# A gated cross-attention block with routed experts: one drain of GpSimd left out

## The chip, the cores and the metric

The kernel runs on one core of a Trainium2 chip. The metric is the device time of one execution in microseconds (us), as the median of several executions. One execution was also taken by the hardware profiler. The engines are PE (TensorE), with PEld for its weight loads, DVE (VectorE), ACT (ScalarE), POOL (GpSimd) and SP (SyncE, which here only issues transfers).

## What is computed

The input `x` holds 64 sequences of 128 tokens of 128 features, 8192 tokens in all. A gated cross-attention comes first, then a gated feed-forward stage in which every token goes through a shared expert and through the one of 8 experts that its router picks.

```python
x = x + tanh(g_xattn[0]) * xattn(layernorm(x), ctx, ctx, W_out, b_out)
x = x + tanh(g_ffn[0])   * ffn(layernorm(x), ...)
# ffn(h):
normed = layernorm(h, ln_w, ln_b)
logits = xf @ router_w                       # xf: the tokens of normed
top_idx, top_score = argmax(logits), sigmoid(max(logits))
# for each expert e, with w = top_score where top_idx == e, else 0
routed += (silu((xf * w) @ gate_w[e]) * ((xf * w) @ up_w[e])) @ down_w[e]
shared  = (silu(xf @ sh_gate) * (xf @ sh_up)) @ sh_down
ffn     = h + routed + shared
```

## The kernel before

Every engine has its program written out by hand, and semaphores alone order the engines among each other. There are two halves.

In the first half the sequences are worked off in 16 groups of 4 (8 pairs of groups): attention, the layer norms, the shared expert and the router's choice. Each token leaves it as a row of 258 floats: the normalised token, the part of the result that is known already, the router's score and the token's number. GpSimd writes these rows into a DRAM tensor `sorted_rows`, sorted by expert: `scatter(g)`, line 418, issues four indirect transfers for a group (one per 128 tokens), 64 in all. The last 24 of them (groups 10 to 15) stand at lines 449 to 453 and after the first drain of line 437.

In the second half the sorted rows are worked off in 71 tiles of 128 tokens, two to a pair, so that there are 36 pairs, numbered 0 to 35 (the last has one tile). SP loads a pair's rows into `srow` (line 322, a ring of 8 pairs). PE transposes them (line 1432), multiplies by gate and up weights (line 1457), transposes the product (line 1472) and multiplies by the down weights (line 1484). DVE ends a pair with `result(n)`: line 1182 copies the token numbers to `res_token`, and line 1183 adds the product and the known part into `res` (which lies in `gate_up`, so the profile calls it gate_up) and raises `t_res`. GpSimd's `store(n)`, line 462, waits for `t_res` to reach n + 1 and issues one indirect transfer per tile that puts its rows where they belong in `out`, 71 in all. `res` is a ring of 8 pairs: `result(n)` waits until `store(n - 8)` has landed. SP loads the rows of pair n as soon as `result(n - 8)` is done; the rows of pairs 12 and up also wait until all 64 scatters have landed.

GpSimd works its program off strictly in order. It has three `pool.drain()`, after which nothing more of its program starts until what it issued before is finished: at line 437 after 40 scatters, at line 456 after the other 24, and at line 469 before the store of pair 20 (`DRAIN_AT`), which is after the first 40 stores. 31 stores follow it. No other engine waits for a drain.

Of the kernel before, what the change touches and what calls it, by code (L numbers as in the profile page):

```python
# [25 lines left out]
def flamingo_kernel(nc, x, ctx_in, g_xattn, g_ffn, w_out, b_out, ln_w, ln_b, router_w,  # L26
                    gate_w, up_w, down_w, sh_gate, sh_up, sh_down, out):
    B, S, H = x.shape
    K = ctx_in.shape[1]
    E, _, I = gate_w.shape  # L30
    assert S == P and H == P and K < P and B % (GROUP * ROW_RING) == 0 and I == 2 * P
    GROUPS = B // GROUP
# [29 lines left out]
    with ExitStack() as stack:  # L62
# [281 lines left out]
        def _(pool):  # L344
# [107 lines left out]
            for g in range(GROUPS - 4, GROUPS):  # L452
                scatter(g)


            pool.drain()

            def store(n):
                slot = n % PAIR_RING
                pool.wait_ge(t_res, n + 1)  # L460
                for i in range(tiles_of(n)):
                    pool.indirect_dma_start(  # L462
                        out=out_rows, out_offset=bass.IndirectOffsetOnAxis(ap=res_token[:, n % RES_RING, i:i + 1], axis=0),
                        in_=res[:, n % RES_RING, i, :], in_offset=None,
                        bounds_check=TOKENS - 1, oob_is_err=False).then_inc(stored[slot], 16)

            for n in range(TILE_PAIRS):
                if n == DRAIN_AT:
                    pool.drain()
                store(n)  # L470
# [1074 lines left out]
```

## Time and profile before

| | |
|---|---|
| median of 3 executions | 309.34 us (308.67 to 309.59) |
| the profiled execution | 310.74 us |
| its span, first to last instruction | 309.0 us |
| mean granted clock of PE | 0.983 |
| busy: PE / DVE / ACT / POOL | 284.8 / 245.5 / 217.6 / 207.2 us |
| transfers issued by POOL | 64 scatters, 71 stores |

Times in the trace are counted from the start of the span. The profiled execution's own time is 1.74 us above its span and 1.40 us above the median of the others.

### The profile page before, as it was taken

Reading aid. Unit: us, or ns where it says so; the run is one execution under the profiler, and the core shown is the slowest. Engines: PE = TensorE matmul, PEld = TensorE weight load, DVE = VectorE, ACT = ScalarE, POOL = GpSimd, SP = SyncE. Lnnn points to the kernel's source line nnn. Section 1 sums busy time; section 2 is a strip of 40 time slices with the busy share of each in tenths; the row PEclk is TensorE's granted clock in tenths of the full one; section 3 lists DMA queues with packets and bytes.
Section 4 is the critical chain, followed back from the end, with each engine's and each line's share of the span. In section 5 each row is a group of like instructions: output and inputs, shape, how many; then the busy total and the mean of one; then the engine's idle time right before and its main releaser. Section 6 shows DMA issues by size and latency. Waiting matters only on the chain. (4 is left out here: it accounts for less than half of the span.)

```text
span 309.0 us, 7908 instructions
## 1 busy us (share of the span) xinstructions
PE 284.8 (92%) x2071; PEld 252.6 (82%) x2071; DVE 245.5 (79%) x913; ACT 217.6 (70%) x518; POOL 207.2 (67%) x316
## 2 busy tenths in 40 slices
PE   4888899999999999999899998998999999999960
PEld 4777798988989889889788797787988889889850
DVE  3667699799799898996999878988877778778750
ACT  3697887897898778978967985665575665665600
POOL 3242470687887987889875777637777665677773
PEclk9997999999999999999999999999999999999995
DMA  6999131062241252021122665534555444453110
GB/s 144 233 346 240 31 98 34 2 181 81 66 147 69 68 168 71 18 83 39 61 80 63 189 196 177 204 102 137 143 140 141 117 141 121 116 144 110 52 38 8
DMA packets 37451, 35.55 MB, mean 115 GB/s; under 512 B 4870, under 2 KB 33801, under 8 KB 37408
## 3 DMA queue, kind: packets, MB, share of 16 engines
q1 hardware_dynamic: 31776, 22.38, 28.5%
q0 software_dynamic: 5344, 12.66, 11.8%
q8 instruction: 19, 0.31, 0.4%
q14 instruction: 24, 0.20, 0.2%
q10 hardware_dynamic: 288, 0.00, 0.0%
HBM read 21.18 MB, written 14.30 MB: 115 GB/s over the span
## 5 line engine op out<-in xcount | busy, mean ns | idle before, releaser
L462 POOL DMA_INDIRECT out<-gate_up,res_token x71 | 71.1, 1002 | 33.7 <-issue 31.8
L418 POOL DMA_INDIRECT sorted_rows<-rows,pos x64 | 64.1, 1002 | 18.5 <-issue 18.1
L689 ACT ACTIVATE xf_hi<-bank,lnb,lnw 128x256 fp32r<-128x256 f32 (+1 forms) x36 | 20.3, 563 | 39.1 <-PE bank L1432 39.1
L1484 PE MATMUL bank<-down,probsT 128*128 x284 | 38.2, 277 | 1.8 <-DVE gate_up L1183 1.5
L1484 PEld LDWEIGHTS bank<-down,probsT 128*128 128x128 f32 x284 | 34.5, 192 | 3.2 <-issue 3.1
L702 ACT ACTIVATE act_s<-bank,srow 128x256 f32<-128x256 f32 x71 | 33.6, 474 | 3.3 <-PE bank L1457 2.8
L1166 DVE SCALAR_TENSOR_TENSOR n1T<-bank,srow,act_s 128x256 f32<-128x256 f32 x71 | 33.7, 482 | 1.9 <-ACT act_s L702 1.7
L406 POOL TENSOR_SCALAR rows<-x,base_scale,base_bias 128x128 f32<-128x128 f32 x56 | 28.6, 523 | 9.3 <-DVE base_bias L837 5.3
L385 POOL TENSOR_SCALAR n<-x_sb,root,x_bias 128x128 f32<-128x128 f32 x60 | 26.2, 460 | 12.3 <-DVE x_bias L755 12.3
L1457 PE MATMUL bank<-gate_up_lo,xf_hi 128*128 x71 | 31.2, 439 | 0.5 <-issue 0.5
L1344 PE MATMUL bank<-down,hid_s 128*128 128x128 f32 x256 | 31.6, 276 | 0.0
L1344 PEld LDWEIGHTS bank<-down,hid_s 128*128 128x128 f32 x256 | 30.1, 192 | 1.7 <-issue 1.5
L1150 DVE TENSOR_TENSOR xf_lo<-xfT,xf_hi 128x256 fp32r<-128x256 f32 (+1 forms) x36 | 15.2, 421 | 17.3 <-ACT xfT L691 16.7
L1457 PE MATMUL bank<-gate_up_hi,xf_hi 128*128 x71 | 28.1, 396 | 0.0
L1457 PE MATMUL bank<-gate_up_hi,xf_lo 128*128 x71 | 28.0, 395 | 0.0
L395 POOL TENSOR_SCALAR rows<-x,root,z_bias 128x128 f32<-128x128 f32 x28 | 12.5, 460 | 22.2 <-DVE z_bias L826 22.2
L524 ACT ACTIVATE act_s<-bank 128x512 f32<-128x512 f32 x32 | 18.0, 588 | 12.9 <-PE bank L1309 8.1
L1175 DVE COPY probsT<-bank 128x512 f32<-128x512 f32 (+1 forms) x36 | 24.2, 673 | 0.2 <-PE bank L1472 0.2
L853 DVE TENSOR_TENSOR hid_s<-bank,act_s 128x512 f32<-128x512 f32 x32 | 21.1, 680 | 2.4 <-ACT act_s L524 2.3
L1472 PEld LDWEIGHTS bank<-ident,n1T 128*128 128x128 f32 x142 | 17.6, 140 | 5.7 <-issue 0.5
L533 ACT ACTIVATE probs<-bank,neg_max 128x120 f32<-128x120 f32 x64 | 22.0, 366 | 0.0
L1472 PE MATMUL bank<-ident,n1T 128*128 128x128 f32 x142 | 21.5, 273 | 0.4 <-DVE probsT L1175 0.4
(157 smaller groups left out, 736.9 us busy)
## 6 DMA issues: line engine op xcount, KB each, us to landing
srow<-sorted_rows SPq DMA_DIRECT2D x71, 129.0 KB
x_sb<-in_x SPq DMA_DIRECT2D x16, 256.0 KB, 3.9
ctx_sb<-in_ctx SPq DMA_DIRECT2D x16, 240.0 KB, 4.1
sorted_rows<-filling SPq DMA_DIRECT2D x9, 129.0 KB
out<-gate_up,res_token POOLq DMA_INDIRECT x71
gate_up<-in_L_ffn_gate_w SPq DMA_DIRECT2D x1, 1024.0 KB, 8.4
gate_up<-in_L_ffn_up_w SPq DMA_DIRECT2D x1, 1024.0 KB, 10.9
sorted_rows<-rows,pos POOLq DMA_INDIRECT x64, 2.8
```

Source lines behind the costliest of these rows:

```text
L385: last = pool.tensor_scalar(n1[:, h, j, :], x_sb[:, g % X_RING, j, :], root[:, q % 2, t:t + 1], x_bias[:, q % 2, t:t + 1], ALU.mult, ALU.add)
L406: last = pool.tensor_scalar(rows[:, at + j, BASE:BASE + H], x1[:, slot, j, :], base_scale[:, slot, j:j + 1], base_bias[:, slot, j:j + 1], ...
L418: pool.indirect_dma_start(out=scratch, out_offset=bass.IndirectOffsetOnAxis(ap=pos[:, p % 2, t:t + 1], axis=0), in_=rows[:, GROUP * slot + ...
L462: pool.indirect_dma_start(out=out_rows, out_offset=bass.IndirectOffsetOnAxis(ap=res_token[:, n % RES_RING, i:i + 1], axis=0), in_=res[:, n ...
L533: last = act.activation(probs[:, h, j, 0:K], b_attn[g % 4][:, j * K:(j + 1) * K], ACT.Exp, bias=neg_max[:, h, j:j + 1], accum_out=probs[:, ...
L702: act.activation(act_r[:, i], b_gur[h][i][:, 0:I], ACT.Silu, scale=srow[:, slot, i, SCORE:SCORE + 1]).then_inc(t_act, 1)
L1166: dve.scalar_tensor_tensor(hid_r[:, h, i], b_gur[h][i][:, I:2 * I], srow[:, slot, i, SCORE:SCORE + 1], act_r[:, i], ALU.mult, ALU.mult).th ...
L1175: dve.tensor_copy(hidT_r[:, h, 0:tiles, :], b_hT[:, 0:tiles * I].rearrange("p (i m) -> p i m", i=tiles)).then_inc(t_hT, 1)
L1344: last = pe.matmul(zd_bank(g)[:, j * H:(j + 1) * H], hid_s[:, h, m, j * P:(j + 1) * P], down[:, E, m, :], start=(m == 0), stop=(m == CHUNK ...
L1457: last = pe.matmul(b_gur[h][i][:, :], xf[:, h, tile], w[:, bass.ds(experts[i], 1), :].rearrange("p a n -> p (a n)"), start=(k == 0), stop= ...
L1472: last = pe.transpose(b_hT[:, at:at + P], hid_r[:, h, i, m * P:(m + 1) * P], ident[:, :])
L1484: last = pe.matmul(b_dn2[:, i * H:(i + 1) * H], hidT_r[:, h, i, m * P:(m + 1) * P], down[:, bass.ds(experts[i], 1), m, :].rearrange("p a n ...
```

## The change

The drain between the last scatter and the first store is left out. No other instruction of any engine is added, removed or moved; the drains at lines 437 and 469 stay.

```diff
@@ -452,9 +452,6 @@
             for g in range(GROUPS - 4, GROUPS):
                 scatter(g)
 
-
-            pool.drain()
-
             def store(n):
                 slot = n % PAIR_RING
                 pool.wait_ge(t_res, n + 1)
@@ -465,6 +462,7 @@
                         bounds_check=TOKENS - 1, oob_is_err=False).then_inc(stored[slot], 16)
 
             for n in range(TILE_PAIRS):
+
                 if n == DRAIN_AT:
                     pool.drain()
                 store(n)
```

## Rows read from the trace of the kernel before

The timelines give, from the left: start in us, length in us, engine, line, operation, tiles written <- tiles read, shapes, how many instructions (x), and in brackets the engine's idle time before it with what ended it ("issue": nothing that the profile shows). The row of a stretch gives its bounds and length, the busy time of PE, PEld, DVE, ACT and POOL with the number of instructions (x), the granted clock of PE (1.00 is full speed), the mean busy share of the DMA engines, and GB/s.

**Rows 1.** The page: span, busy time by engine, chain that ended last
```profile
span 309.0 us, 7908 instructions
...
PE 284.8 (92%) x2071; PEld 252.6 (82%) x2071; DVE 245.5 (79%) x913; ACT 217.6 (70%) x518; POOL 207.2 (67%) x316
...
POOL out L462 0%
```

**Rows 2.** Busy time by stretch, with count, clock and DMA share
```profile
200.00:205.00 5.00, 4.75 (x32) 4.06 (x32) 3.91 (x10) 2.58 (x6) 0.08 (x1) 1.00 0.43 112
205.00:214.00 9.00, 8.39 (x55) 6.87 (x54) 8.68 (x27) 4.97 (x11) 6.87 (x8) 1.00 0.40 118
...
229.00:260.00 31.00, 31.00 (x212) 27.64 (x211) 24.66 (x64) 19.18 (x42) 21.92 (x22) 1.00 0.48 133
```

**Rows 3.** Timeline of DVE, results of pairs 20, 30, 32 and 35
```profile
259.39 0.16 DVE L1182 COPY res_token<-srow 128x2 int32<-128x2 int32 x1
259.46 0.42 DVE L1183 TENSOR_TENSOR gate_up<-bank,srow 128x256 f32<-128x256 f32 x1
...
289.01 0.42 DVE L1183 TENSOR_TENSOR gate_up<-bank,srow 128x256 f32<-128x256 f32 x1
...
294.81 0.42 DVE L1183 TENSOR_TENSOR gate_up<-bank,srow 128x256 f32<-128x256 f32 x1
...
300.25 0.28 DVE L1183 TENSOR_TENSOR gate_up<-bank,srow 128x128 f32<-128x128 f32 x1
```

**Rows 4.** Timeline of POOL around the drain that stays, and at the end
```profile
259.12 0.98 POOL L462 DMA_INDIRECT out<-gate_up,res_token  x1 [0.30 <-issue]
264.23 0.98 POOL L462 DMA_INDIRECT out<-gate_up,res_token  x1 [4.13 <-issue]
...
296.01 0.98 POOL L462 DMA_INDIRECT out<-gate_up,res_token  x1 [0.58 <-issue]
...
303.71 0.98 POOL L462 DMA_INDIRECT out<-gate_up,res_token  x1 [0.31 <-issue]
```

**Rows 5.** Timeline of DVE, first results of the second half
```profile
198.85 0.42 DVE L1183 TENSOR_TENSOR gate_up<-bank,srow 128x256 f32<-128x256 f32 x1
...
200.96 0.42 DVE L1183 TENSOR_TENSOR gate_up<-bank,srow 128x256 f32<-128x256 f32 x1
...
205.54 0.37 DVE L1182 COPY res_token<-srow 128x2 int32<-128x2 int32 x1
205.62 0.42 DVE L1183 TENSOR_TENSOR gate_up<-bank,srow 128x256 f32<-128x256 f32 x1
...
208.93 0.41 DVE L1183 TENSOR_TENSOR gate_up<-bank,srow 128x256 f32<-128x256 f32 x1
...
226.96 0.42 DVE L1183 TENSOR_TENSOR gate_up<-bank,srow 128x256 f32<-128x256 f32 x1
```

**Rows 6.** Timeline of POOL where it gets in step with the results
```profile
228.17 1.10 POOL L462 DMA_INDIRECT out<-gate_up,res_token  x1 [0.41 <-issue]
...
231.12 1.10 POOL L462 DMA_INDIRECT out<-gate_up,res_token  x1 [0.58 <-issue]
```

**Rows 7.** Timeline of POOL around the drain: start, length, line, [idle before]
```profile
198.94 0.96 POOL L418 DMA_INDIRECT sorted_rows<-rows,pos  x1 [0.30 <-issue]
204.92 1.00 POOL L462 DMA_INDIRECT out<-gate_up,res_token  x1 [5.02 <-issue]
```

**Rows 8.** Timeline of POOL around the first drain
```profile
160.18 0.96 POOL L418 DMA_INDIRECT sorted_rows<-rows,pos  x1 [0.31 <-issue]
164.82 1.74 POOL L406 TENSOR_SCALAR rows<-x,base_scale,base_bias 128x128 f32<-128x128 f32 x4 [3.68 <-issue]
```

**Rows 9.** Line L418: from issue of a scatter to its landing
```profile
DMA to landing us min/median/max: 2.4/2.8/4.3
```

**Rows 10.** Timeline of SP's queue: row loads from 200 us on
```profile
200.06 15.18 SPq L322 DMA_DIRECT2D srow<-sorted_rows  x10
```

**Rows 11.** Timeline of PE: the transposes of pair 8
```profile
214.20 0.38 PE L1432 MATMUL bank<-ident,srow 128*128 128x128 f32 x2
```

## The prediction

> **What bounds the kernel now.** The page comes first. PE is busy for 284.8 of 309.0 us and POOL for 207.2, yet the chain that ended last names nothing but POOL's line L462 with 0% of the span [rows 1]: it breaks off at the last store, so it can't say what paces the second half. The busy time by stretch can. From 229 to 260 us PE is busy for 31.00 of 31.00 us [rows 2], and DVE delivers the results of pairs 20 and 30 at 259.46 and 289.01 [rows 3], which is 29.55 us for ten pairs or 2.955 us for one. PE sets that pace; stores only follow it.
>
> How closely they follow is read from POOL's timeline. Six issues lie between the starts 296.01 and 303.71 [rows 4]: 1.283 us from one store to the next when nothing holds them up, so 2.567 us for a pair. POOL thus gains 2.955 - 2.567 = 0.388 us per pair whenever it is late. When it is in time, a pair's first store starts 0.79 us after its result: result 9 ends at 226.96 + 0.42 = 227.38 [rows 5], its store starts at 228.17, and the gap before a first store is 0.58 from then on [rows 6]. At the very end the results come faster than 2.567 us, since PE's last pairs are no longer interleaved with others: result 32 ends at 295.23, and its store still starts 0.78 later, at 296.01; result 35 ends at 300.53 [rows 3], but its store starts only at 303.71 [rows 4], six issues behind 296.01. So the end of the kernel is result 32, plus 0.78, plus 7.70 for six issues, plus 0.98 for the last, plus the 4.3 us until it has landed and the program ends (309.0 - 304.69).
>
> **What the change removes.** The last scatter ends at 198.94 + 0.96 = 199.90 and the first store starts at 204.92: 5.02 us idle [rows 7], where back-to-back issues have 0.30 to 0.31 between them [rows 4, 8]. The drain therefore costs POOL 5.02 - 0.30 = 4.72 us. It is plausible as a wait for the last scatter to land: a scatter takes 2.4 to 4.3 us from issue to landing [rows 9]. Nothing else can hold the first store, since result 0 ended at 198.85 + 0.42 = 199.27 [rows 5].
>
> Without it the stores of pair 0 start at 200.20 and 201.48, those of pair 1 at 202.77 and 204.05 (result 1 was there at 201.38). Pair 2 must wait for its result, which ends at 206.04 [rows 5], so its store starts at 206.83; pair 3's at 209.34 + 0.79 = 210.13. POOL is in step with the results from pair 2, at about 207 us, where it was in step from pair 9, at 228.17. The 4.72 us are turned into idle time of POOL, spread over the waits for pairs 2 to 9.
>
> **Who was waiting for those early stores.** DVE's result 8 waits for store 0 to have landed. Store 0's second transfer is the one after 204.92, done issuing at about 207.2; with the longest landing, 4.3 us, it has landed by 211.5. Result 8 comes one pair before 226.96, at about 224.0. The wait is met 12 us early now and 17 us early then: nothing gained. SP waits for results and scatters and for no store; its loads for pair 8 go out from 200.06 [rows 10], and PE first reads them at 214.20 [rows 11], 14 us later. The removed drain also holds nothing up on another engine. So the direct term is 0.
>
> **Where the drain that stays is met.** POOL is in step in both versions long before pair 20, so the last store of pair 19 again starts at 259.12. The drain then gives 4.13 us of idle time before the store of pair 20 at 264.23 [rows 4]. In step, that store would have started at 259.88 + 0.79 = 260.67, so it is 3.56 us late. Gaining 0.388 us per pair, POOL needs 9.2 pairs. At pair 32, 24 issues later, it could start at 264.23 + 24 x 1.283 = 295.02, and the result allows 296.01: a slack of 0.99 us. This is the number to watch. As long as the second drain grows by less than 0.99 us, the end doesn't move.
>
> What the change does to that drain: it now stands after 64 undrained issues (24 scatters and 40 stores) in place of 40. The trace has three drains: 3.68 us of idle time behind 40 scatters [rows 8], 5.02 behind 24, 4.13 behind 40 stores. The count doesn't order them; whether the last issue before them is a scatter (128 rows of 258 floats) or a store (128 rows of 128) does it no better, since scatters stand on both sides. I take 0 for the growth. The two bounds are 0, and growth by count, 4.13 x 24/40 = 2.48 us.
>
> The Trainium skill bears on it by itself. Its page "DMA: Bandwidth & Descriptors", section "Anatomy of one DMA — SWDGE (gpsimd) path", puts a GpSimd transfer at about 2.0 us plus its bytes at 436 GB/s, which is 2.3 us for a scatter; by that figure the drain would have cost about 2 us and not 4.72, and the sum would still be 0. The measured gap is what I used.
>
> **A side term.** In the backlog POOL's issues fall on other moments of DVE's cycle. DVE's small copy at 205.54 takes 0.37 us and ends at 205.91, just as POOL's store of 204.92 + 1.00 = 205.92 does; in step it takes 0.16 [rows 3, 5, 7]. That copy is ahead of result 2, which PE waits for, in a stretch where PE isn't full: it is busy 4.75 of 5.00 us and then 8.39 of 9.00, so it idles 0.86 us from 200 to 214 [rows 2]. With the stores in step this copy's 0.21 us should go, and PE may be up to that much earlier from there on. An upper bound is all of the idle time, 0.86 us; a lower bound is a loss of the same 0.21, if the stores now at 200.20 to 205 hit another DVE instruction. I take 0.2 us gained at the most likely. The Trainium skill's page "SBUF — State Buffer", section "Who interferes with whom", has DVE and GpSimd exclude each other on a shared port, and its box on DMAs issued by GpSimd names the writing of their descriptors; the equal end times above agree, and by that rule too the sum would be a few tenths.
>
> The two transfers brought forward into 200 to 205 share the DMA engines with SP's loads. Those engines are busy for 0.43 of that stretch [rows 2], and the loads have 14 us; even a full delay of one landing, 4.3 us, is hidden. If that cover were gone, PE would stand still by the same amount.
>
> **Sum.** 310.74 for the profiled execution, less 0 for the drain, less 0.2: 310.5. Against the median of 309.34 the same terms give 309.1 us.
>
> **The rivals.**
> 1. *Ends slower: the longer undrained run is paid for.* Its place is the drain before pair 20, or a full list of unfinished issues before it. For it: 64 in a row has not occurred before, so no row shows it. Against it: the 40th store still follows the 39th after 0.30 us [rows 4], and the three drains don't grow with the count. It decides from 0.99 us on. By count the drain grows 2.48, the end 2.48 - 0.99 = 1.49: 310.8. If POOL also had to stop for 5.02 us (the longest gap seen) between pairs 8 and 19, it would be at most 4.7 us late at pair 20 on top of 3.56; less the 0.99, that is 3.7: 313.0. Chance 0.09. The skill's page "DMA: Bandwidth & Descriptors" gives 16-byte descriptors (section "Terms") and, for a transfer over 128 partitions, 9 per DMA engine (section "The descriptor swizzle"), and "SBUF — State Buffer" (section "SBUF size: 192, 224, or 256?") an area for them of 16 KiB per partition; 16384 / 16 / 9 makes an estimate of 113 transfers, so by these pages 64 would not fill it. No run here shows that.
> 2. *The whole 4.72 us comes off.* For it: the chain that ended last is on POOL [rows 1], and POOL is the engine that the drain stops. Against it: POOL waits for results from pair 9 to pair 19 in the present kernel. 304.6. Chance 0.02.
> 3. *The smoother start of the second half gives much more than 0.2.* All of PE's idle time from 200 to 214 would go: 308.5. For it: the collision at 205.9 [rows 5, 7]. Against it: DVE has its own table work there. Chance 0.07, and only 0.02 for reaching 0.93 us.
> 4. *The drain wasn't what POOL waited for,* and the first store stays near 204.9. For it: the profile puts the gap down to "issue" and shows no drain. Against it: 3.68 and 4.13 stand at exactly the two other drains. The time is that of no change, 309.3. Chance 0.05.
> The forecast has the remaining 0.77.
>
> **The numbers.** A measurement of this kernel tells about 0.3%, 0.93 us, from no change. Faster by more: 0.02 + 0.02 and a little for scatter of the measurement, 0.05. Slower by more: 0.09, since even rival 1's smaller price exceeds it. Same: 0.86. The range must leave out at most 2 in 10: below, 308.5 of rival 3; above, no change and the 0.21 loss, and the scatter of the runs before (0.92 us from lowest to highest), 310.1. I keep 308.4 to 310.2.
>
> **What the next profile would show.** The first store starts at 200.2, without the gap of 5.02; the gaps of 0.58 before a pair's first store begin at pair 2 or 3, not 9; the gap before pair 20 is 4.1 at about 264; the last store starts at 303.5 to 303.7; PE's idle time from 200 to 214 is at most 0.86. I'm wrong if the gap before pair 20 exceeds 5.1 us, if a new gap of microseconds stands among stores 16 to 39, or if the results of pairs 2 to 9 come at a different pace.

## The result, and the profile after

| | before | changed |
|---|---|---|
| median of 20 executions | 309.32 us (308.15 to 311.05) | 310.39 us (309.33 to 312.86) |
| profiled execution, its span | 310.74 us, 309.0 us | 311.64 us, 309.9 us |

The changed kernel is slower: the ratio is 1.0041, with a 95% interval of 1.0025 to 1.0057, which is 1.3 us (0.8 to 1.8). The forecast was no change at 309.1, with a range up to 310.2. The stores now stand on line 459, `result(n)` on 1180 and 1181.

The page of the changed kernel shows the same picture as [rows 1], with a span 0.9 us longer and a chain that still breaks off at the last store.

```profile
span 309.9 us, 7907 instructions
...
PE 286.0 (92%) x2071; PEld 254.2 (82%) x2071; DVE 244.4 (79%) x913; ACT 217.6 (70%) x518; POOL 206.9 (67%) x316
...
POOL out L459 1%
```

POOL's timeline from the last scatter to the store of pair 20 (its columns are those of [rows 7]):

```profile
199.08 0.96 POOL L418 DMA_INDIRECT sorted_rows<-rows,pos  x1 [0.31 <-issue]
200.34 1.00 POOL L459 DMA_INDIRECT out<-gate_up,res_token  x1 [0.30 <-issue]
...
206.83 0.97 POOL L459 DMA_INDIRECT out<-gate_up,res_token  x1 [1.63 <-DVE gate_up L1181]
...
219.25 1.10 POOL L459 DMA_INDIRECT out<-gate_up,res_token  x1 [0.73 <-DVE gate_up L1181]
...
222.19 1.10 POOL L459 DMA_INDIRECT out<-gate_up,res_token  x1 [0.56 <-issue]
...
259.03 0.98 POOL L459 DMA_INDIRECT out<-gate_up,res_token  x1 [0.30 <-issue]
266.11 0.98 POOL L459 DMA_INDIRECT out<-gate_up,res_token  x1 [6.10 <-DVE gate_up L1181]
```

The gap of 5.02 us is gone, and the first store starts at 200.34. POOL waits for the result of pair 2, at 206.83, as forecast. The steady gaps of 0.56 to 0.58 begin at pair 7 (222.19), later than the forecast pair 2 or 3, but long before pair 20. The last row is what was not forecast: the drain ahead of pair 20 now idles POOL for 6.10 us where it took 4.13 [rows 4], from the same point of the program (the last store of pair 19 starts at 259.03, before at 259.12). From there every store is issued back to back, and the last ones of the same timeline start at:

```profile
303.33 0.98 POOL L459 DMA_INDIRECT out<-gate_up,res_token  x1 [0.30 <-issue]
304.61 0.98 POOL L459 DMA_INDIRECT out<-gate_up,res_token  x1 [0.30 <-issue]
```

304.61 against 303.71 [rows 4]: 0.90 us later, all of the difference between the spans. DVE's last result ends when it did before, at 300.53 [rows 3]:

```profile
300.25 0.28 DVE L1181 TENSOR_TENSOR gate_up<-bank,srow 128x128 f32<-128x128 f32 x1
```

So the second half delivered its results no later, and only POOL's backlog at the end grew. DVE's timeline at the start of the second half, and the busy time by stretch, answer to [rows 5] and [rows 2]:

```profile
198.94 0.42 DVE L1181 TENSOR_TENSOR gate_up<-bank,srow 128x256 f32<-128x256 f32 x1
...
201.00 0.34 DVE L1180 COPY res_token<-srow 128x2 int32<-128x2 int32 x1
...
205.54 0.17 DVE L1180 COPY res_token<-srow 128x2 int32<-128x2 int32 x1
205.62 0.42 DVE L1181 TENSOR_TENSOR gate_up<-bank,srow 128x256 f32<-128x256 f32 x1
...
226.87 0.42 DVE L1181 TENSOR_TENSOR gate_up<-bank,srow 128x256 f32<-128x256 f32 x1
```

```profile
200.00:205.00 5.00, 4.82 (x33) 4.14 (x33) 3.99 (x11) 2.56 (x6) 3.78 (x5) 1.00 0.54 150
205.00:214.00 9.00, 8.47 (x55) 6.96 (x54) 8.68 (x27) 4.99 (x11) 4.42 (x6) 1.00 0.38 111
```

The copy at 205.54 takes 0.17 us instead of 0.37; another one, at 201.00, takes 0.34, and it ends at 201.34, where the issue of the store that started at 200.34 ends too. From the end of result 0 (199.36, now) to the end of result 9 (227.29) it is 27.93 us, and 28.11 before. In the traces of all kernels below this stretch is 27.90 to 28.03 us without the removed drain (eight traces) and 27.94 to 28.43 with it (five). PE's idle time from 200 to 214 is 14 - 13.29 = 0.71 us, and 0.86 before.

### The profile page after: what moved, and what is told of

Its sections match the earlier page's. It is cut to its first block and busy times, and to the rows that moved or that the text cites. A ratio compares the mean times of both kernels' runs of the same rounds, so it can differ in the third digit from the quotient of the medians.

```text
span 309.9 us, 7907 instructions
## 1 busy us (share of the span) xinstructions
PE 286.0 (92%) x2071; PEld 254.2 (82%) x2071; DVE 244.4 (79%) x913; ACT 217.6 (70%) x518; POOL 206.9 (67%) x316
## 5 line engine op out<-in xcount | busy, mean ns | idle before, releaser
L418 POOL DMA_INDIRECT sorted_rows<-rows,pos x64 | 63.9, 998 | 18.5 <-issue 18.1
```

What stands on the lines that cost most here:

```text
L418: pool.indirect_dma_start(out=scratch, out_offset=bass.IndirectOffsetOnAxis(ap=pos[:, p % 2, t:t + 1], axis=0), in_=rows[:, GROUP * slot + ...
```

## The experiments

**The theory after the result.** A drain of GpSimd takes the longer of two things: the landing of the last transfer, and a fixed part plus a price for each issue that no earlier drain has cleared, whether it has landed or not. From 4.13 us behind 40 and 6.10 behind 64 the price is 1.97/24 = 82 ns and the fixed part 0.85 us. The document calls the uncleared issues a list; no trace shows such a list, only the price. The rivals: the list fills up; scatters in it cost more than stores; a transfer lands late near 260 us; the start of the second half is to blame.

**No second drain.**

```diff
--- changed kernel
-                if n == DRAIN_AT:
-                    pool.drain()
                 store(n)
```

> The changed kernel without the drain ahead of pair 20 too: 40 issues, the first drain, then 95 issues with none. Theory A (a drain's length grows with the number of issues that no drain has cleared: 4.13 us behind 40, 6.10 behind 64, so 82 ns for each, and in the changed kernel this growth of 1.97 less the slack of 0.99 is the whole loss): no gap before pair 20, POOL in step until pair 32, last store at 303.6, time that of the kernel before, 309.3, or at most 0.3 below it. Theory B (the run of issues without a drain is itself what costs, by a list that fills up): a new gap of microseconds somewhere behind the 64th issue, or gaps over 0.30 us between the two stores of a pair, and a last store later than 304.6. Theory C (the start of the second half is to blame, not the drain): still 1 us above the kernel before.

It took 314.34 us (ratio to the kernel before 1.0170, 1.0148 to 1.0192): theory A as written, which is the theory above, was wrong by 5 us here. POOL's timeline has no gap ahead of pair 20 and no new one, and its last store is this:

```profile
301.79 0.98 POOL L459 DMA_INDIRECT out<-gate_up,res_token  x1 [0.30 <-issue]
```

It follows DVE's last result (298.70 in this execution) by 3.09 us, as in the kernel before (3.18), so POOL did keep in step. Yet the span is 312.3 us: it ends 9.53 us after the end of that store, where the kernel before ends 309.0 - 304.69 = 4.31 us after it. No instruction of any engine stands in that stretch of the trace. 95 issues were uncleared at the end here, 31 in the kernel before. So the end of the program has the same kind of price: 5.22/64 = 82 ns. Theory B's gaps aren't there either.

**The drain at pair 10.**

```diff
--- changed kernel
-DRAIN_AT = 20
+DRAIN_AT = 10
```

> The changed kernel with the drain ahead of pair 10 in place of pair 20: 24 scatters and 20 stores stand undrained before it, 51 stores follow. Theory A: the drain's gap is 4.13 + 4 x 0.082 = 4.5 us, made up by pair 20, last store at 303.6, time 309.3 as the kernel before. Theory D (the drain is long whenever scatters are among what it clears, whatever the count): gap 6 us, made up too, time the same. Theory C: 1 us above the kernel before.

310.62 us, ratio 1.0054 (1.0033 to 1.0074). POOL's timeline, the stores behind the drain and at the end:

```profile
233.26 0.97 POOL L459 DMA_INDIRECT out<-gate_up,res_token  x1 [4.46 <-issue]
...
301.97 0.98 POOL L459 DMA_INDIRECT out<-gate_up,res_token  x1 [0.30 <-issue]
```

The gap is 4.46 us, the 4.5 of theory A, with 24 scatters in a list of 44. Theory D, which wanted 6, falls. The time is not that of the kernel before, since 51 issues are left for the end: it takes 308.9 - 302.95 = 5.95 us, 1.64 more than with 31.

**Many drains.**

```diff
--- kernel before
-                if n == DRAIN_AT:
+                if n in (1, 2, 4, 8, 16, 32):
                     pool.drain()
```

> The kernel before, with drains ahead of pairs 1, 2, 4, 8, 16 and 32 in place of the one ahead of pair 20: they stand behind 2, 2, 4, 8, 16 and 32 stores. Theory A: gaps grow by 82 ns for each store once they exceed the landing of the last one; from 4.13 us behind 40: 3.5 us behind 32, and at or near a floor of about 2.5 to 3.5 us for the small counts. Theory D or one in which only the landing counts: all gaps equal, near 4.1 us. The drain ahead of pair 32 makes the end later by its gap less about 0.3, since POOL has no time left to make it up.

POOL's timeline, the first store behind each drain, and the last store:

```profile
208.88 0.98 POOL L462 DMA_INDIRECT out<-gate_up,res_token  x1 [2.19 <-issue]
...
213.53 0.98 POOL L462 DMA_INDIRECT out<-gate_up,res_token  x1 [2.39 <-DVE gate_up L1183]
...
221.74 0.98 POOL L462 DMA_INDIRECT out<-gate_up,res_token  x1 [3.22 <-DVE gate_up L1183]
...
234.85 0.98 POOL L462 DMA_INDIRECT out<-gate_up,res_token  x1 [3.14 <-issue]
...
258.35 0.98 POOL L462 DMA_INDIRECT out<-gate_up,res_token  x1 [3.28 <-issue]
...
302.86 0.97 POOL L462 DMA_INDIRECT out<-gate_up,res_token  x1 [3.47 <-issue]
...
310.55 0.98 POOL L462 DMA_INDIRECT out<-gate_up,res_token  x1 [0.30 <-issue]
```

Behind 2, 2, 4, 8, 16 and 32 stores the gaps are 2.19, 2.39, 3.22, 3.14, 3.28 and 3.47 us. There is a floor of 3.1 to 3.3 from 4 to 16 issues, and 0.85 + 32 x 0.082 = 3.47 is met. The end takes 313.9 - 311.53 = 2.37 us with 7 uncleared. The time of this one execution, 315.65 us, holds the backlog of the drain at pair 32.

**Landed first.** Two kernels tell landing and list apart. Both wait at pair 20 until all earlier stores have landed, and one of them then drains.

```diff
--- changed kernel
                 if n == DRAIN_AT:
+                    for slot in range(PAIR_RING):
+                        pool.wait_ge(stored[slot], 32 * len(range(slot, n, PAIR_RING)))
                     pool.drain()                 # left out in the second kernel
```

> The changed kernel, but POOL first waits until all stores up to pair 19 have landed and drains only then, ahead of pair 20. Theory A: landing (2.4 to 3 us from the last issue) and then the drain's own work on 64 entries, which can't hide behind the landing any more: a gap of at least 6.1, and up to 9 us if all its work begins at the drain. Theory E (the drain only waits for something to land that takes long): the gap is 6.1 or less, as the wait has then been met already.

> The changed kernel with no drain ahead of pair 20, but with POOL waiting there until all earlier stores have landed. It gives the landing alone. Theory: gap about 2.5 to 3 us; taken from the 7.62 us of the kernel that waits and then drains, it leaves about 4.8 us for the drain's own work on 64 issues, near 64 x 0.082 = 5.2. The end, with 95 uncleared, again takes 9.5 us behind the last store. If a landing takes over 5 us there, the growth was a landing and not the count.

POOL's timeline with wait and drain, then with the wait alone:

```profile
266.52 0.98 POOL L459 DMA_INDIRECT out<-gate_up,res_token  x1 [7.62 <-issue]
...
305.17 0.98 POOL L459 DMA_INDIRECT out<-gate_up,res_token  x1 [0.30 <-issue]
```

```profile
261.47 0.98 POOL L459 DMA_INDIRECT out<-gate_up,res_token  x1 [2.28 <-issue]
...
302.81 0.98 POOL L459 DMA_INDIRECT out<-gate_up,res_token  x1 [0.30 <-issue]
```

The wait alone costs a gap of 2.28 us, so nothing lands late near 260. Wait and drain cost 7.62. The drain thus works for 5.34 us on transfers that have all landed: 83 ns for each of 64, if no fixed part is taken off. The plain drain took 6.10, which is 1.52 less than wait and drain together, so part of the two overlaps when the drain isn't made to wait. Without the drain the end takes 313.4 - 303.79 = 9.61 us, again with 95 uncleared. These kernels took 312.19 and 315.07 us, one execution each. Theory E is refuted.

**The remedy without the removed drain.**

```diff
--- changed kernel
-                if n == DRAIN_AT:
+                if n in (6, 20):
                     pool.drain()
```

> The changed kernel with one drain more, ahead of pair 6. It clears 24 scatters and 12 stores early, so that the drain ahead of pair 20 again stands behind 28 issues only. By the theory that a drain takes the longer of a landing (about 3.3 us) and 0.85 us + 82 ns for each uncleared issue: gap ahead of pair 6 3.8 us (36 issues), ahead of pair 20 3.3 us, in step by pair 29, last store about 0.9 us earlier than in the changed kernel, the stretch from the end of the last store to the end of the span 4.3 us (31 issues), time 309.2, so the loss of the change is gone although the drain it removed is still away. If instead the missing drain ahead of the stores is to blame in some other way: still 310.4.

308.73 us, ratio 0.9973 (0.9948 to 0.9998). POOL's timeline, the stores behind the two drains and the last:

```profile
220.72 0.98 POOL L459 DMA_INDIRECT out<-gate_up,res_token  x1 [4.09 <-issue]
...
261.39 0.98 POOL L459 DMA_INDIRECT out<-gate_up,res_token  x1 [3.27 <-DVE gate_up L1181]
...
301.74 0.98 POOL L459 DMA_INDIRECT out<-gate_up,res_token  x1 [0.31 <-issue]
```

The drain ahead of pair 6 stands behind 36 issues and takes 4.09 us, where 3.8 was expected: a miss of 0.29 us that no run explains. It was made up long before the end. The drain ahead of pair 20, behind 28, is back to 3.27 us. The end of the span is 8.46 us behind DVE's last result (298.64 here), against 8.47 in the kernel before (309.0 - 300.53) and 9.37 in the changed one (309.9 - 300.53). The loss is gone with the removed drain still away. The kernel came out 0.8 us below the kernel before, where the theory has no more than the 0.2 of the side term. Most of this surplus goes with the granted clock: it was 0.987 or more in 9 of 12 executions of this kernel and in 10 of 23 of the kernel before. Among these the median spans are 306.9 and 307.15 us, 0.25 apart; among those with 0.983 to 0.986 they are 308.1 and 308.55.

**Fewer issues left at the end.**

```diff
--- kernel before
-                if n == DRAIN_AT:
+                if n in (12, 24):
                     pool.drain()
```

> The kernel before with drains ahead of pairs 12 and 24 in place of pair 20. The theory adds a second place where uncleared issues are paid for: the end of the program, where the stretch behind the last store was 2.37 us with 7 issues uncleared, 4.31 with 31, 5.95 with 51 and 9.53 with 95, that is 1.77 us + 82 ns for each. Here 23 are left: 3.65 us. The drain ahead of pair 24 stands behind 24 issues, takes about 3.3 us and is made up by pair 31 or 32. Expected: last store as before (303.6), span 0.66 us shorter, time 308.5 to 308.7. If the end does not depend on the count: no change, 309.2.

308.41 us, ratio 0.9971 (0.9954 to 0.9988), and on the second occasion:

> The same kernel as before_12_and_24, once more, beside the one with drains at 8 and 24 on the same chip. Expected 0.2 to 0.3% below the kernel before, as the first time (0.9971).

308.55 us, ratio 0.9969 (0.9952 to 0.9986). POOL's timeline of the first:

```profile
238.56 0.98 POOL L462 DMA_INDIRECT out<-gate_up,res_token  x1 [3.10 <-DVE gate_up L1183]
...
274.02 0.98 POOL L462 DMA_INDIRECT out<-gate_up,res_token  x1 [3.10 <-DVE gate_up L1183]
...
302.71 0.98 POOL L462 DMA_INDIRECT out<-gate_up,res_token  x1 [0.30 <-issue]
```

Both drains stand behind 24 stores and take 3.10 us, the last store is 3.08 us behind DVE's last result (299.63), and the end takes 307.4 - 303.69 = 3.71 us instead of 4.31. This kernel beats both kernels, by 0.7 us on the count of its spans (7.77 behind the last result instead of 8.47).

The same with the removed drain away:

```diff
--- changed kernel
-                if n == DRAIN_AT:
+                if n in (8, 24):
                     pool.drain()
```

> The changed kernel (no drain ahead of the stores) with drains ahead of pairs 8 and 24 in place of pair 20: they stand behind 40 and 32 issues, and 23 are left at the end. Theory (a drain takes the longer of a landing and 0.85 us + 82 ns for each uncleared issue, the end 1.77 us + 82 ns for each): gaps 4.1 and 3.5 us, the second made up by pair 32 but for 0.1 to 0.2 us, end 3.7 us behind the last store; 0.5 us below the kernel before, as with the drains at 12 and 24. If leaving out the drain ahead of the stores is worth something of its own, it is 0.2 us or more below that kernel.

308.46 us, ratio 0.9973 (0.9951 to 0.9995). POOL's timeline:

```profile
226.87 0.98 POOL L459 DMA_INDIRECT out<-gate_up,res_token  x1 [4.14 <-issue]
...
273.45 1.15 POOL L459 DMA_INDIRECT out<-gate_up,res_token  x1 [3.48 <-DVE gate_up L1181]
...
302.13 0.98 POOL L459 DMA_INDIRECT out<-gate_up,res_token  x1 [0.30 <-issue]
```

The second drain takes 3.48 us behind 32 issues (0.85 + 2.62), too long by a little to be made up: the last store is 3.46 us behind DVE's last result (298.67), 0.38 more than with the drains at 12 and 24, where 0.1 to 0.2 was expected. Between these two the times tell no difference, so leaving out the drain ahead of the stores shows no worth of its own.

**The far ends.**

```diff
--- kernel before
-DRAIN_AT = 20
+DRAIN_AT = 30
```

> The kernel before with its last drain ahead of pair 30 in place of 20: 60 stores and no scatter stand before it. Theory (count alone): gap 0.85 + 60 x 0.082 = 5.8 us; it can't be made up, so the last store starts 4.5 us later; behind it only 11 issues are uncleared, so the end takes 2.4 to 2.7 instead of 4.3 us. Net 2.7 to 2.9 us slower, 312.0. If scatters in the list were what makes a drain long: gap about 4.1, net 1.1 slower.

312.83 us, ratio 1.0108 (1.0080 to 1.0136). POOL's timeline:

```profile
294.60 0.98 POOL L462 DMA_INDIRECT out<-gate_up,res_token  x1 [5.76 <-DVE gate_up L1183]
...
307.44 0.98 POOL L462 DMA_INDIRECT out<-gate_up,res_token  x1 [0.30 <-issue]
```

The gap is 5.76 us behind 60 stores and no scatter (theory 5.8; 4.1 if scatters mattered), and the end takes 311.1 - 308.42 = 2.68 us with 11 uncleared.

```diff
--- changed kernel
-                if c == PAIRS:
-                    pool.drain()
```

> The changed kernel without the first drain too, so that 64 scatters and 40 stores, 104 issues, stand before the drain ahead of pair 20. Theory: gap 0.85 + 104 x 0.082 = 9.4 us, POOL can't make it up, last store 4.3 to 4.5 us later than in the kernel before and nothing else longer behind it (31 issues left, 4.3 us); time 313 to 314 if the first drain's 3.7 us of POOL's time are not on the path. If the list can hold fewer than 104 issues, a new gap stands earlier and this one is shorter.

314.14 us, where 313 to 314 was expected, ratio 1.0136 (1.0109 to 1.0163). POOL's timeline at pair 20 and at the end, then at the place of the first drain:

```profile
268.68 1.15 POOL L457 DMA_INDIRECT out<-gate_up,res_token  x1 [9.38 <-DVE gate_up L1179]
...
307.52 0.98 POOL L457 DMA_INDIRECT out<-gate_up,res_token  x1 [0.30 <-issue]
```

```profile
158.84 0.96 POOL L418 DMA_INDIRECT sorted_rows<-rows,pos  x1 [0.30 <-issue]
162.80 2.02 POOL L406 TENSOR_SCALAR rows<-x,base_scale,base_bias 128x128 f32<-128x128 f32 x4 [3.00 <-DVE base_bias L833]
```

The gap behind 104 issues is 9.38 us, and 0.85 + 104 x 0.082 = 9.4. The list took 104 without a stall. At the place of the first drain POOL is idle for 3.00 us although nothing drains there: it waits for DVE. The first drain was nearly free for that reason (3.68 us idle with it [rows 8]), and it took 40 issues off the next list.

The same drains settle one more rival, which no run was made for: that the price goes by the time since the last drain and not by the count. In the changed kernel the 40 scatters ahead of the first drain are issued from 65.43 to 161.88, over 96 us, and POOL idles for 3.75 us at it (3.64 to 4.04 in the twelve traces that have this drain). From there to the drain ahead of pair 20 it is 94 us, with 64 issues, and that drain takes 6.10.

All of it in one table (times in us):

| kernel | uncleared at the drain | its gap | 0.85 + 82 ns each | uncleared at the end | end of last store to end of span |
|---|---|---|---|---|---|
| many drains | 16; 32 | 3.28; 3.47 | 2.16; 3.47 | 7 | 2.37 |
| changed, 8 and 24 | 40; 32 | 4.14; 3.48 | 4.13; 3.47 | 23 | 3.69 |
| changed, 6 and 20 | 36; 28 | 4.09; 3.27 | 3.80; 3.15 | 31 | 4.38 |
| drain at 30 | 60 | 5.76 | 5.77 | 11 | 2.68 |
| before, 12 and 24 | 24; 24 | 3.10; 3.10 | 2.82; 2.82 | 23 | 3.71 |
| before | 40 | 4.13 | 4.13 | 31 | 4.31 |
| changed | 64 | 6.10 | 6.10 | 31 | 4.31 |
| changed, at 10 | 44 | 4.46 | 4.46 | 51 | 5.95 |
| changed, none | | | | 95 | 9.53 |
| changed, all at 20 | 104 | 9.38 | 9.38 | 31 | 4.30 |

The rows at 40 and 64 gave the fit; those at 32, 44, 60 and 104 test it, with one trace each but for 32. The last column follows 1.77 us + 82 ns for each: 2.67 at 11, 3.66 at 23, 4.31 at 31, 5.95 at 51, 9.56 at 95. Every transfer here has 128 rows, so a price per transfer and a price per row are not told apart.

## Why the prediction was wrong

**Right:** what paces the second half, and the end as result 32 plus issues, are borne out: the last store follows result 35 by 3.08 to 3.18 us wherever POOL is in step. The first store started at 200.34 for a forecast 200.20, pair 2's at 206.83 as forecast, and no engine waited for a store.

**Right, and small:** the side term. 0.2 us was forecast, and the stretch from result 0 to result 9 is 28.11 - 27.93 = 0.18 us shorter. It couldn't reach the end, because POOL had a backlog there.

**The step that failed** is "I take 0 for the growth" of the drain ahead of pair 20. It grew from 4.13 to 6.10, by 1.97. Both the slack and its use were right: 1.97 - 0.99 = 0.98, less the 0.09 by which pair 19's last store came earlier, is 0.89, and the last store was 0.90 later. Rival 1 is what happened, with its price by count (2.48) a quarter too high, since it had no fixed part. Its chance of 0.09 was far too small for a term whose bounds straddled the slack.

The upper end of the range is too low by its own terms as well: 309.34, 0.21 and 0.92 make 310.47, and not 310.1.

**Why the growth was taken as 0:** "The count doesn't order them" was said of three gaps, 3.68 behind 40, 5.02 behind 24 and 4.13 behind 40. The first and the third stand behind the same count, so they can show no slope. They even agree, once it is seen what follows each. An issue starts 0.30 us behind another issue, but a computing instruction starts at once behind one, as in POOL's timeline of the changed kernel:

```profile
176.80 0.96 POOL L418 DMA_INDIRECT sorted_rows<-rows,pos  x1 [0.30 <-issue]
177.79 1.73 POOL L395 TENSOR_SCALAR rows<-x,root,z_bias 128x128 f32<-128x128 f32 x4
```

That is 0.03 us, so with an issue behind it the first drain's 3.68 would be about 3.95 (an estimate), near the 4.13 of the line. DVE, for which POOL waits 3.00 us there in any case, didn't set it. The 5.02 is the row that misled. It lies well above the 2.8 that the list of 24 would give, and gaps at this place were 3.90 to 5.02 in the kernels that kept the drain: here something other than the list decides, most likely the landing of the last scatters. In the trace of the changed kernel scatters take 3.3 to 3.9 us to land from 190 us on, and 2.4 to 3.1 from 150 to 165. This is argued and was not tried by itself. A floor hides the slope wherever it is higher, and the only row with another count was such a one.

**Also wrong:** the 4.3 us behind the last store were put down to its landing. With 7 issues uncleared they are 2.37, 1.94 less for 24 issues fewer, so by the line 2.54 of the 4.31 us are the price of the 31 uncleared issues. It didn't enter the sum, since 31 stayed 31, but it is where the kernel could be made faster.

The estimate of 113 transfers, made from figures of the Trainium skill's pages "DMA: Bandwidth & Descriptors" (sections "Terms" and "The descriptor swizzle") and "SBUF — State Buffer" (section "SBUF size: 192, 224, or 256?"), agrees with these runs as far as they go: 104 went in without a stall. It was beside the point, since the price is paid with no stall at all.

## What to carry to other kernels

A drain that costs an idle engine nothing may still be paying another wait's bill. Before one is removed, find the next drain and the end of the program, count the indirect transfers of GpSimd that each would then have to clear, at 82 ns apiece here, and compare with the slack behind it. In this kernel drains belong where the engine waits anyway, and the last one as late as its gap can still be made up.

## What the hardware showed that was not expected

- Transfers issued by GpSimd still cost a drain time after they have landed: with all of them landed, a drain worked 5.34 us behind 64 of them.
- The end of a program pays the same price without any drain in it: 9.53 us behind the last store with 95 uncleared issues, 2.37 us with 7.
- The price is the same for scatters of 258 floats a row and stores of 128 (44 with 24 scatters: 4.46 us; 60 stores alone: 5.76 us). Issuing a store grew no longer: the last two of the kernel with 95 uncleared start 1.28 us apart (300.51 and 301.79), as stores do in the kernel before (1.283).
